# A tower of pairwise products: four blocks in rounded passes, and a transfer that adds a quarter of the slices

## What was changed

All four full blocks go as three rounded passes, so that none is left in plain fp32; the passes on the high parts stand after step 4. ScalarE's rounding, VectorE's rests and the split of the first filter cover four blocks instead of two. Of a duo's four quarters of slices (512 columns for each position), an accumulating DMA, issued by GpSimd once ScalarE has scaled the third quarter, adds the third to the second; GpSimd adds the fourth to the first, waits for the transfer, then adds the second quarter and folds on as before. The gathers stand between the issue of the transfer and the fold. `filter0_sum` and `twice`, used at the start alone, now lie in the buffer of `total`.

```diff
--- before.py
+++ after.py
@@ -54,8 +54,8 @@
 
 PAIRS_AFTER = [0, 2]
 
-ROUNDED = 2
-FULL_AFTER, HIGH_AFTER, RESTS_AFTER, LAST_CONTRACT_AFTER = 4, 5, 5, 6
+ROUNDED = 0
+FULL_AFTER, HIGH_AFTER, RESTS_AFTER, LAST_CONTRACT_AFTER = 4, 4, 5, 6
 REPEAT_AFTER = [0, 2]
 LAST_COPIES, ROUND_AFTER, REST_AFTER = 3, 3, 3
 
@@ -105,7 +105,6 @@
 
 
         identity = sb("identity", [P, P])
-        filter0_sum = sb("filter0_sum", [P, BLOCKS, MAPS])
         filter1_full = sb("filter1_full", [P, FIELDS * MAPS])
         filter1_high = sb("filter1_high", [P, FIELDS * MAPS], fp32r)
         filter1_low = sb("filter1_low", [P, FIELDS * MAPS], fp32r)
@@ -120,9 +119,6 @@
         fields = sb("fields", [P, 2, TILES, FIELDS])
         early = sb("early", [P, FIELDS, TILES])
         early_t = sb("early_t", [P, P])
-
-        twice = sb("twice", [P, TILES, 2 * FIELDS])
-
         repeated = sb("repeated", [P, 2, COLS])
 
         pairs = sb("pairs", [P, 2, BLOCKS, COLS])
@@ -142,6 +138,11 @@
 
         scaled = sb("scaled", [P, 2, 2, S_FILLS * COLS])
         total = sb("total", [P, 2, COLS])
+
+
+        no_total = total[:, :, :].rearrange("p a c -> p (a c)")
+        filter0_sum = no_total[:, 0:BLOCKS * MAPS].rearrange("p (t n) -> p t n", t=BLOCKS)
+        twice = no_total[:, BLOCKS * MAPS:BLOCKS * MAPS + TILES * 2 * FIELDS].rearrange("p (j f) -> p j f", j=TILES)
         pooled0_wide = sb("pooled0_wide", [P, BATCH_TILES * COLS])
 
         pooled0 = pooled0_wide[:, :].rearrange("p (t c) -> p t c", t=BATCH_TILES)[:, :, 0:P]
@@ -222,6 +223,7 @@
         chain_added = sem("chain_added")
         fill_scaled = sem("fill_scaled")
         folded = sem("folded")
+        transferred = sem("transferred")
         pooled_folded = sem("pooled_folded")
         total_added = sem("total_added")
         pooled1_added = sem("pooled1_added")
@@ -377,22 +379,30 @@
                                         bass.IndirectOffsetOnAxis(ap=ids_all[:, bt, f:f + 1], axis=0)
                                         ).then_inc(rows_gathered, 16)
 
-            def fold_duo(bt, g, duo):
-
-                G = bt * GROUPS_OF_BT + g
-                before = (G * DUOS + duo) * FOLDS
+            def add_by_transfer(n):
+
+                tiles = scaled[:, n % DUOS, :, :]
+                pool.wait_ge(fill_scaled, n * (2 * S_FILLS) + 2 * 3)
+                pool.dma_start(tiles[:, :, COLS:2 * COLS], tiles[:, :, 2 * COLS:3 * COLS],
+                               accum_op=ALU.add).then_inc(transferred, 16)
+
+            def fold_duo(n):
+
+                G, duo = n // DUOS, n % DUOS
                 tiles = scaled[:, duo, :, :]
-                pool.wait_ge(fill_scaled, (G * DUOS + duo + 1) * (2 * S_FILLS))
-                pool.wait_ge(chain_added, (G * DUOS + duo + 1) * V_ADDS)
-                for n, width in enumerate((1024, 512, 256)):
-                    if n:
-                        pool.wait_ge(folded, before + n)
-                    nc.gpsimd.tensor_tensor(tiles[:, :, 0:width], tiles[:, :, 0:width], tiles[:, :, width:2 * width],
+                pool.wait_ge(fill_scaled, (n + 1) * (2 * S_FILLS))
+                pool.wait_ge(chain_added, (n + 1) * V_ADDS)
+                for k, (width, other) in enumerate(((COLS, 3 * COLS), (COLS, COLS), (256, 256))):
+                    if k:
+                        pool.wait_ge(folded, n * FOLDS + k)
+                    if k == 1:
+                        pool.wait_ge(transferred, (n + 1) * 16)
+                    nc.gpsimd.tensor_tensor(tiles[:, :, 0:width], tiles[:, :, 0:width], tiles[:, :, other:other + width],
                                             ALU.add).then_inc(folded, 1)
-                pool.wait_ge(folded, before + 3)
+                pool.wait_ge(folded, n * FOLDS + 3)
                 if positive(G - 1):
                     pool.wait_ge(total_added, (G - 1) * TILES)
-                here = total[:, g % 2, duo * 2 * MAPS:(duo + 1) * 2 * MAPS].rearrange("p (j n) -> p j n", j=2)
+                here = total[:, G % 2, duo * 2 * MAPS:(duo + 1) * 2 * MAPS].rearrange("p (j n) -> p j n", j=2)
                 nc.gpsimd.tensor_tensor(here, tiles[:, :, 0:MAPS], tiles[:, :, MAPS:2 * MAPS],
                                         ALU.add).then_inc(folded, 1)
 
@@ -413,13 +423,14 @@
                 if n == DENSE_WANTED:
                     nc.gpsimd.memset(early_t[0:1, 0:1], 0.0).then_inc(dense_wanted, 1)
             for n in range(GROUPS * DUOS):
-                fold_duo(n // (GROUPS_OF_BT * DUOS), n // DUOS % GROUPS_OF_BT, n % DUOS)
-                first = FIELDS + AHEAD + n * GATHERS
-                for bt, f in rows[first:first + GATHERS]:
+                add_by_transfer(n)
+                first = FIELDS + AHEAD + (n - 1) * GATHERS
+                for bt, f in rows[first:first + GATHERS] if n else []:
                     gather(bt, f)
-                bt, left = n // (GROUPS_OF_BT * DUOS), -(n + 1) % (GROUPS_OF_BT * DUOS)
+                bt, left = n // (GROUPS_OF_BT * DUOS), -n % (GROUPS_OF_BT * DUOS)
                 if left == 1:
                     fold_pooled(bt)
+                fold_duo(n)
 
         @block.scalar
         def _(act):
```

## The program it belongs to

```python
e = jnp.stack([tbl_f[ids[:, f]] for f in range(32)], axis=1)   # (1024, 32 fields, 32)
prev = e
for W in (filter_0, filter_1):               # (1, 32*32, 128) and (1, 32*128, 128)
    z = jnp.einsum('bhd,bmd->bhmd', e, prev).reshape(b, h * m, d)
    prev = relu(jnp.einsum('bpd,pn->bnd', z, W[0]))
    outs.append(prev)
z = jnp.sum(jnp.concatenate(outs, axis=1), axis=-1)            # (1024, 256)
h = concatenate([z, dense_ctx], axis=1)
h = relu(h @ W_top1 + b_top1); h = relu(h @ W_top2 + b_top2); y = h @ W_top3
```

## Baseline

| what | before |
|---|---|
| median of three runs | 1736.94 us |
| profiled execution: its time | 1738.54 us |
| profiled execution: its span | 1736.8 us |
| TensorE (PE) busy | 1699.4 us, 98% |
| VectorE (DVE) busy | 1553.0 us, 89% |
| GpSimd (POOL) busy | 1501.6 us, 86% |
| ScalarE (ACT) busy | 1362.2 us, 78% |
| granted TensorE clock | 0.999 |
| chain that ended last, by engine | PE 97%, POOL 2% |

### Profiler output for the unedited kernel

How to read it: one execution, slowest core, us unless ns; L and a number is a source line. 1 busy time by engine, 2 the same in 40 slices (tenths; PEclk the granted TensorE clock), 3 DMA queues, 4 the chain that set the end, 5 groups by cost and what they waited for, 6 DMA issues and landing times.

```text
span 1736.8 us, 35120 instructions
## 1 busy us (share of the span) xinstructions
PE 1699.4 (98%) x7037; PEld 1312.2 (76%) x7037; DVE 1553.0 (89%) x4777; ACT 1362.2 (78%) x4710; POOL 1501.6 (86%) x791
## 2 busy tenths in 40 slices
PE   2999999999999999999999999999999999999999
PEld 1777777777777777777777777777777777777774
DVE  3799999999999999999999999999999999999983
ACT  2788788878778778877887878878877877887783
POOL 7798999998989989989999899999999987877774
PEclk9999999999999999999999999999999999999999
DMA  4222122122122122122122122212212212212200
GB/s 102 87 82 65 59 81 72 51 81 81 42 80 82 44 79 81 45 79 81 51 73 81 60 63 81 70 53 81 75 49 81 81 43 76 79 42 75 79 1 1
DMA packets 87282, 115.79 MB, mean 67 GB/s; under 512 B 15752, under 2 KB 37576, under 8 KB 87257
## 3 DMA queue, kind: packets, MB, share of 16 engines
q1 hardware_dynamic: 78242, 110.57, 20.0%
q0 software_dynamic: 8192, 4.21, 1.5%
q10 hardware_dynamic: 823, 0.75, 0.1%
HBM read 107.22 MB, written 8.26 MB: 66 GB/s over the span
## 4 chain that ended last, share of the span: by engine, by line
PE 97%; POOL 2%; issue 0%; ACT 0%; DMA 0%; DVE 0%; ACTq 0%; POOLq 0%
PE inner L884 27%; PE inner L882 27%; PE inner L883 27%; PE maps_sum L809 6%; PE maps_sum L822 2%; PE maps_sum L826 2%; PE maps_sum L823 2%; POOL embedded L376 1%; PE maps_sum L804 1%; PE inner L954 1%; PE inner L863 1%; POOL scaled L390 0%; PE inner L947 0%; PE inner L942 0%; PE maps_sum L793 0%
## 5 line engine op out<-in xcount | busy, mean ns | idle before, releaser
L541 ACT ACTIVATE scaled<-inner,fields 128x128 f32<-128x128 f32 x4096 | 1110.7, 382 | 283.5 <-PE inner L884 260.0
L390 POOL TENSOR_TENSOR scaled<-scaled 128x2048 f32<-128x2048 f32 (+2 forms) x384 | 1149.2, 2993 | 132.2 <-DVE scaled L732 108.5
L732 DVE SCALAR_TENSOR_TENSOR scaled<-inner,fields,scaled 128x128 f32<-128x128 f32 x4096 | 1132.6, 345 | 114.5 <-PE inner L884 82.7
L882 PE MATMUL inner<-filter_high,maps_low 128*128 128x512 f32 x2048 | 839.5, 410 | 1.1 <-DVE maps_low L685 1.0
L884 PE MATMUL inner<-filter_high,maps_high 128*128 128x512 f32 x2048 | 809.4, 395 | 0.0
L883 PE MATMUL inner<-filter_low,maps_high 128*128 128x512 f32 x2048 | 807.2, 394 | 0.0
L882 PEld LDWEIGHTS inner<-filter_high,maps_low 128*128 128x128 f32 x2048 | 385.8, 188 | 114.9 <-issue 24.3
L883 PEld LDWEIGHTS inner<-filter_low,maps_high 128*128 128x128 f32 x2048 | 386.4, 189 | 97.8 <-issue 14.8
L884 PEld LDWEIGHTS inner<-filter_high,maps_high 128*128 128x128 f32 x2048 | 385.3, 188 | 90.5
L376 POOL DMA_INDIRECT embedded<-in_tbl,ids_all x256 | 247.7, 967 | 68.7 <-issue 48.1
L673 DVE TENSOR_TENSOR pairs<-pairs,spread 128x1280 f32<-128x1280 f32 x126 | 186.9, 1483 | 0.0
(11 more groups left out here) (85 smaller groups left out, 511.4 us busy)
## 6 DMA issues: line engine op xcount, KB each, us to landing
pairs<-wrapped_fields SPq DMA_DIRECT2D x313, 256.0 KB, 4.4
repeated<-wrapped_fields SPq DMA_DIRECT2D x63, 256.0 KB, 2.9
wrapped_fields<-early_t SPq DMA_DIRECT2D x126, 64.0 KB
embedded<-in_tbl,ids_all POOLq DMA_INDIRECT x256
top<-in_W_top SPq DMA_DIRECT2D x2, 256.0 KB, 8.2
top<-in_W_top SPq DMA_DIRECT2D x1, 512.0 KB, 6.4
pairs<-wrapped_fields ACTq DMA_DIRECT2D x2, 256.0 KB, 4.7
ids_all<-in_ids SPq DMA_DIRECT2D x1, 112.0 KB, 2.3
```

The source lines that it names most:

```text
L390: nc.gpsimd.tensor_tensor(tiles[:, :, 0:width], tiles[:, :, 0:width], tiles[:, :, width:2 * width], ALU.add).then_inc(folded, 1)
L541: last = nc.scalar.activation(scaled[:, duo, a, at:at + MAPS], s_banks[a][:, c * MAPS:(c + 1) * MAPS], ACT.Copy, scale=fields[:, par, j, i ...
L732: nc.vector.scalar_tensor_tensor(out=acc, in0=v_banks[step % 2 * 2 + a][:, c * MAPS:(c + 1) * MAPS], scalar=fields[:, par, duo * 2 + a, h: ...
L882: nc.tensor.matmul(y[:, :], low, filter1_high[:, cols], start=True, stop=False)
```

## Measured

Faster: a run takes 0.97% less time than it did.

The median fell from 1736.77 to 1719.96 us (four runs each; the 1736.94 above is the median of the first three): ratio 0.9903, 95% interval 0.9885 to 0.992, so faster by 14 to 20 us.

What follows compares the result with a forecast made beforehand. The prediction took TensorE's passes to bound the kernel as long as no other engine makes it wait: 1737 us, minus 21 for fewer passes, plus 3 for waits, gives 1719 us, range 1713 to 1765.

Steps and rivals of the forecast that it cites:

- 0.34 us a group: On TensorE's path: two plain fp32 blocks (1.72 us) become six rounded passes (1.38 us); 63 x 0.34 = 21 us saved.
- 2 to 3 us for waits on the split maps at the group's edge: At the group's edge: an allowance of 2 to 3 us in all for waits on the split maps.
- busy for 25.0 of a group's 25.5 us: VectorE, off the path: with the longer rests it is busy some 25.0 of a group's new 25.5 us, fitting narrowly.
- rests went from 1.75 to 2.8 us: VectorE, off the path: subtracting 2560 columns instead of 1536 at 1.75 us takes an estimated 1.1 us more.
- the slow case: Transfer takes 8 us or more, so GpSimd needs 14 us a duo instead of 12.9; about 1860 us; slower had 0.27.
- 2.9 us less per duo against 1.5 for the issue: GpSimd: loses a 5.27 us pass, keeps two of 2.41, 2.9 us less per duo, against perhaps 1.5 for issuing.

## Review

### Why the prediction was right

**The cause of the gain.** TensorE sets the pace, and the change gives it less to do: two blocks in plain fp32, 1.72 us a group, became six rounded passes of 0.23 us. The median group went from 25.78 to 25.49 us, 63 times, and the kernel from 1736.77 to 1719.96 us. The forecast was 0.34 us a group and 1719 us in all: right in size, and in mechanism as far as TensorE goes. The passes themselves give slightly more: in a run with the same passes in which VectorE left out the rests of two blocks (and the folds were the old ones), a group took 25.43 us and the kernel 1716.49.

**What was taken off for waits.** The prediction took off 2 to 3 us for waits on the split maps at the group's edge, because VectorE would be busy for 25.0 of a group's 25.5 us. It was busy for 868.67 of 900 us, 24.6 of 25.49, and its rests went from 1.75 to 2.8 us as forecast. The two groups just named differ by 0.06 us, and 63 x 0.06 = 4 us is near the allowance. But the waits are not seen where they were expected: on the page after, TensorE waits for the split maps for 1.0 us in the whole kernel, as on the page before, and between 400 and 1400 us the profile names no wait of TensorE at all:

```profile
L893 PE MATMUL inner<-filter_high,maps_low 128*128 128x512 f32 x2048 | 816.4, 399 | 1.0 <-DVE maps_low L696 1.0
```

What the 0.06 us is made of is not shown; the two kernels differ in the transfer as well as in the rests, and the intervals of their times overlap. So this term came out in size by luck.

**What the prediction put off the path, and is not.** It summed GpSimd's work as work that ends in time either way, left out what the longer rests (VectorE's subtraction of the rounded pairs from the pairs) take from GpSimd's folds, and looked at the transfer only as a risk. In truth the transfer makes the gain possible: the time came out right although the prediction gave no reason why the transfer was needed. With the passes and the long rests but the old folds the kernel took 1744.71 us, 8 us more than before and 25 more than with the transfer. The transfer without the passes took 1736.18 us, no change. So the two parts of the change do not add: -0.2 and +8.3 us alone, -16.8 together.

**How the rests reach the path.** GpSimd's fold stands almost still while VectorE subtracts the rests. Before the change (GpSimd, then VectorE):

```profile
805.69 8.50 POOL L390 TENSOR_TENSOR scaled<-scaled 128x2048 f32<-128x2048 f32 x3 [0.51 <-DVE scaled L732]
...
817.91 9.87 POOL L390 TENSOR_TENSOR scaled<-scaled 128x2048 f32<-128x2048 f32 x3 [0.55 <-DVE scaled L732]
827.86 0.74 POOL L396 TENSOR_TENSOR total<-scaled 128x256 f32<-128x256 f32 x1
```

```profile
808.68 1.49 DVE L673 TENSOR_TENSOR pairs<-pairs,spread 128x1280 f32<-128x1280 f32 x1
...
817.68 1.75 DVE L679 TENSOR_TENSOR rests<-pairs,rounded 128x1536 fp32r<-128x1536 f32 x1
```

The fold from 805.69 takes 8.50 us, although VectorE makes pairs from 808.68 in that time, with one operand in PSUM and one in SBUF. The fold from 817.91 meets 1.5 us of the rests, both of whose operands lie in SBUF, and takes 1.37 us more. After the change (GpSimd, VectorE, then ScalarE):

```profile
809.27 8.71 POOL L400 TENSOR_TENSOR scaled<-scaled 128x1024 f32<-128x1024 f32 x3 [1.00 <-DVE scaled L743]
818.05 0.74 POOL L406 TENSOR_TENSOR total<-scaled 128x256 f32<-128x256 f32 x1
818.73 1.31 POOL L386 DMA_DIRECT2D scaled<-scaled  x1
...
822.69 6.29 POOL L400 TENSOR_TENSOR scaled<-scaled 128x1024 f32<-128x1024 f32 x3
```

```profile
809.04 2.81 DVE L690 TENSOR_TENSOR rests<-pairs,rounded 128x2560 fp32r<-128x2560 f32 x1
```

```profile
821.07 2.17 ACT L552 ACTIVATE scaled<-inner,fields 128x128 f32<-128x128 f32 x8 [0.62 <-PE inner L895]
```

The fold from 809.27 meets 2.6 us of the rests and takes 8.71 us, the other one 6.29: 2.4 us more. It is so throughout: before, the 61 folds that met the rests took 9.56 to 9.88 us and the 67 others 8.30 to 8.52; after, 62 took 8.48 to 8.73 and 66 took 6.14 to 6.33. The Trainium skill has a rule for this (SBUF — State Buffer, "Who interferes with whom"): a VectorE instruction with two SBUF inputs contends with a GpSimd instruction that reads SBUF. The folds of both traces agree with it.

ScalarE may reuse a duo's buffer only when its fold has ended. Before the change that fold ended at 827.86 + 0.74 = 828.6 and ScalarE came to the buffer at 830.03. It starts some 0.3 us after a fold that it waits for, so 1.1 us were left. Another microsecond of rests, and a group 0.3 us shorter, use that up: with the passes and the long rests but the old folds, the fold took 10.9 instead of 9.87 us and ScalarE started right behind it. With the transfer the fold ends at 818.79, and ScalarE comes at 821.07, 2.3 us later; over the whole trace never less than 1.2 us later.

**The transfer's length.** The prediction saw slower times only if the transfer took 8 us or more. It landed 5.0 us after its issue at the median and 7.6 at the longest, never less than 1.0 us before GpSimd's second pass began, and the waits of the profile after show no pass of GpSimd waiting for it (waited for: us in total, times, longest, from 400 to 1400 us):

```profile
ACT scaled L552 <- PE inner L895: 130.2, 167, 1.6
...
POOL scaled L400 <- DVE scaled L743: 34.5, 35, 1.1
```

GpSimd's folds wait for VectorE's chain alone, and ScalarE for TensorE; the 1.2 us that always lie between a fold's end and ScalarE say the same. (The prediction's price for the slow case, 14 us a duo instead of 12.9 and about 1860 us, is a little low: 1.1 us in each of 126 duos on top of 1737 make some 1876.)

**What the transfer gives GpSimd.** The prediction counted 2.9 us less per duo against 1.5 for the issue: 2.8 us a group. The issue took 1.3 us, but the pass that went away was priced at its mean, 5.27 us, which mixes passes that met the rests with others, 6.0 and 4.6 us; without it, the first pass that is left meets them. With the transfer alone GpSimd's busy time in the steady 900 us fell from 818.60 to 764.92, 1.5 us a group. With the whole change it is 809.33, since the longer rests and the shorter group take most of that back; with the passes and the long rests but the old folds it was 845.50. What counts for the gain is that the fold itself, between the end of VectorE's chain and the reuse of the buffer, became shorter: the issue and the transfer lie before that stretch.

### What to carry to other kernels

When work is taken from the engine that sets the pace, count again for each other engine whether its ring of waits (produce, fold, free the buffer, produce) still closes within the new, shorter period, and count in that ring what an instruction of one engine takes from another. A part that gains nothing alone can be what lets the other part gain, so undo parts of a change one at a time before any is called useless. Work moved ahead of the last producer (here by a transfer on the slices that are ready first) shortens a ring, and in the ring that counts for more than the engine's total of busy time.

### What was not expected of the hardware

VectorE's subtraction with both operands in SBUF held GpSimd's folds up for 1.4 us of 1.5 and 2.4 us of 2.6 that they ran side by side, while a fold that ran beside the pairs' product, with one operand in PSUM, took the usual 8.50 us. In every fold that met the subtraction, the subtraction had begun first; what happens when the fold begins first no run here shows. An accumulating transfer of 512 KB within SBUF landed 5.0 us after its issue, beside pair loads of 256 KB that landed in 4.9 us, against 4.4 before.
